# Register reads moved and warming products halved in an attention and mixture-of-experts kernel

### What is the reference?

```python
x = x + attention(layernorm(x)) # x: 4 x 512 tokens of 128, fp32; linear attention, 16 heads, features elu + 1
h = layernorm(x).reshape(2048, 128)
probs = softmax(h @ Wr) # 8 experts
e = argmax(probs)       # one expert for each token
y = gelu(h @ W1[e] + b1[e]) @ W2[e] + b2[e]   # hidden width 512
x = x + max(probs) * y
```

### Which lines change?

In the program of VectorE the two register reads for the later tiles move ahead of the normalisation of tile 6, and one bias step moves behind that of tile 7. In TensorE's program the reads come two tiles earlier and ahead of the transpose. Twenty-six of the warming products become 52 with half the columns. On GpSimd the bounds of the scatters are put into registers once, and two waits trade places.

```diff
-WARM_LAST = (2, 9, 2, 11, 4)
+WARM_LAST = (2, 18, 4, 22, 8)
...
+            last_row = pool.to_reg((E + 1) * REGION - 1)
+            last_token = pool.to_reg(TOK - 1)
+
             def scatter_rows(b, js):
+                pool.wait_ge(prob_s, b + 1)
                 pool.wait_ge(slot_at_s, b + 1)
-                pool.wait_ge(prob_s, b + 1)
...
-                        in_=rows[:, t, :], in_offset=None, bounds_check=(E + 1) * REGION - 1, oob_is_err=False)\
+                        in_=rows[:, t, :], in_offset=None, bounds_check=last_row, oob_is_err=False)\
...
-                    in_=slot[:, i, xs], in_offset=None, bounds_check=TOK - 1, oob_is_err=False)\
+                    in_=slot[:, i, xs], in_offset=None, bounds_check=last_token, oob_is_err=False)\
...
-            normal_rows(EARLY + 1)
-            late(21)
-            dve.wait_ge(b2_in, 16)
-            add_bias(0, biased=False)
-            add_bias(1, biased=False)
-            add_bias(2, biased=False)
-            output_rows(3, biased=False)
-            add_bias(3, biased=False)
-            add_bias(4)
             dve.wait_ge(middle_expert, 1)
             expert += late_values(mybir.EngineType.DVE, EARLY)
             dve.wait_ge(late_expert, 1)
             expert += late_values(mybir.EngineType.DVE, EARLY + MIDDLE)
+            normal_rows(EARLY + 1)
+            late(21)
+            dve.wait_ge(b2_in, 16)
+            for i in range(3):
+                add_bias(i, biased=False)
+            output_rows(3, biased=False)
+            add_bias(3, biased=False)
             normal_rows(EARLY + MIDDLE)
+            add_bias(4)
...
-            def keep_warm(n, dst):
+            def keep_warm(n, dst, cols=BANK):
                 for _ in range(n):
-                    pe.matmul(dst, ones_bf[:, 0:P], ones_bf[:], start=True, stop=True)
+                    pe.matmul(dst[:, 0:cols], ones_bf[:, 0:P], ones_bf[:, 0:cols], start=True, stop=True)
...
-            keep_warm(WARM_LAST[1], warm2_ps)
+            keep_warm(WARM_LAST[1], warm2_ps, BANK // 2)
             scores_T(B - 1)
-            keep_warm(WARM_LAST[2], warm2_ps)
+            keep_warm(WARM_LAST[2], warm2_ps, BANK // 2)
             product_o(B - 1)
             pe.wait_ge(early_expert, 1)
             expert = list(tile_values(mybir.EngineType.PE, expert_a, E - 1))
-            keep_warm(WARM_LAST[3], warm2_ps)
+            keep_warm(WARM_LAST[3], warm2_ps, BANK // 2)
...
-            keep_warm(WARM_LAST[4], warm2_ps)
+            keep_warm(WARM_LAST[4], warm2_ps, BANK // 2)
...
+                if i + 2 == EARLY:
+                    pe.wait_ge(middle_expert, 1)
+                if i + 2 == EARLY + MIDDLE:
+                    pe.wait_ge(late_expert, 1)
+                if late_group(i + 2):
+                    expert += late_values(mybir.EngineType.PE, i + 2)
                 if rows_late:
                     slots_T(i + 2)
-                if i == EARLY:
-                    pe.wait_ge(middle_expert, 1)
-                if i == EARLY + MIDDLE:
-                    pe.wait_ge(late_expert, 1)
-                if late_group(i):
-                    expert += late_values(mybir.EngineType.PE, i)
                 down(i)
```

### What did one profiled run look like?

The page is one execution under the profiler, slowest core; times in us unless marked ns, Lnnn a source line. Parts: engine busy times, 40 slices in busy tenths (PEclk is TensorE's granted clock), DMA queues, the critical chain, the costliest instruction groups (busy, mean ns, idle before and its releaser), DMA issues.

```text
span 101.2 us, 2599 instructions
## 1 busy us (share of the span) xinstructions
PE 88.6 (88%) x700; PEld 76.8 (76%) x700; DVE 70.7 (70%) x322; ACT 57.7 (57%) x179; POOL 56.6 (56%) x100
## 2 busy tenths in 40 slices
PE   4979999999989969998999993999999999999600
PEld 1337978978975868463899892999999999999500
DVE  4889957398789898959799477568668668653400
ACT  3153985756704451656477886475785775776200
POOL 6544928913278488775157238874553653653640
PEclk9999999999999999999999999999999999999998
DMA  2999999991000101134202244544211000010000
GB/s 53 306 318 348 368 308 292 315 299 41 0 27 27 53 27 36 53 73 117 53 23 75 69 98 131 132 124 115 71 32 45 22 10 13 24 32 22 0 0 0
DMA packets 12125, 10.52 MB, mean 104 GB/s; under 512 B 1472, under 2 KB 9920, under 8 KB 12112
## 3 DMA queue, kind: packets, MB, share of 16 engines
q1 hardware_dynamic: 10576, 7.82, 28.6%
q0 software_dynamic: 1248, 2.14, 6.4%
q10 hardware_dynamic: 288, 0.40, 1.2%
HBM read 7.68 MB, written 3.13 MB: 107 GB/s over the span
## 4 chain that ended last, share of the span: by engine, by line
PE 56%; DVE 16%; DMA 7%; issue 7%; ACT 4%; POOL 2%; POOLq 2%; DVEq 2%; SPq 1%; ACTq 0%
PE psum L1331 15%; PE psum L1315 14%; PE psum L1117 4%; DMA slot<-routed_rows 4%; PE psum L1159 4%; DMA routed_rows<-rows,slot_at 3%; DVE sc L727 3%; PE psum L1194 3%; PE psum L1300 2%; DVE zed L723 2%; PE psum L1176 2%; PE psum L1185 2%; PE psum L1137 2%; POOLq L83 2%; DVEq L290 1%
## 5 line engine op out<-in xcount | busy, mean ns | idle before, releaser
L422 POOL DMA_INDIRECT out_dram<-slot x23 | 22.8, 991 | 18.6 <-DVE slot L990 11.8
L612 ACT ACTIVATE hid<-psum,b_sb 128x128 f32<-128x128 f32 x92 | 26.4, 369 | 10.4 <-PE psum L1315 10.4
L1331 PE MATMUL psum<-w_sb,hid 128*128 x184 | 24.3, 276 | 0.6 <-ACT hid L612 0.6
L1315 PE MATMUL psum<-tT,w_st 128*128 128x128 f32 x184 | 24.2, 276 | 0.0
L1331 PEld LDWEIGHTS psum<-w_sb,hid 128*128 128x128 f32 x184 | 22.3, 192 | 0.9 <-issue 0.8
L414 POOL DMA_INDIRECT routed_rows<-rows,slot_at x16 | 16.1, 1006 | 11.4 <-DVE rows L801 3.5
L1315 PEld LDWEIGHTS psum<-tT,w_st 128*128 128x128 f32 x184 | 22.3, 192 | 0.0
L990 DVE SCALAR_TENSOR_TENSOR slot<-psum,slot 128x128 f32<-128x128 f32 x23 | 8.0, 349 | 9.5 <-PE psum L1331 9.4
L1244 PE MATMUL psum<-ones_bf 128*128 128x512 bf16 x39 | 11.2, 430 | 1.5 <-DVE ones_bf L645 1.5
L954 DVE COPY w_st<-w_sb 128x512 f32 x17 | 7.2, 430 | 3.1 <-PE psum L1315 2.1
L961 DVE TENSOR_SCALAR hb<-slot 128x128 f32<-128x128 f32 x21 | 7.1, 337 | 2.6 <-DMA slot<-routed_rows 1.3
(11 more groups left out here) (203 smaller groups left out, 152.0 us busy)
## 6 DMA issues: line engine op xcount, KB each, us to landing
w_sb<-in_W_dram SPq DMA_DIRECT2D x2, 1024.0 KB, 8.7
w_sb<-in_W_dram SPq DMA_DIRECT2D x4, 512.0 KB, 10.0
slot<-routed_rows SPq DMA_DIRECT2D x23, 66.0 KB, 2.0
x_sb<-in_x_dram SPq DMA_DIRECT2D x3, 256.0 KB, 4.5
routed_rows<-pad_rows SPq DMA_DIRECT2D x1, 528.0 KB, 7.3
b_sb<-in_b_dram SPq DMA_DIRECT2D x1, 512.0 KB, 7.8
out_dram<-slot POOLq DMA_INDIRECT x23
w_sb<-in_wcat_dram ACTq DMA_DIRECT2D x1, 264.5 KB, 3.5
```

What stands on the lines that cost most here:

```text
L422: pool.indirect_dma_start(out=out_flat, out_offset=bass.IndirectOffsetOnAxis(ap=slot[:, i, NUMBER:NUMBER + 1].bitcast(U32), axis=0), in_=s ...
L612: act.activation(hid[:, i % 2, c, :], src[:, c * P:(c + 1) * P], ACT.Gelu, bias=b1_sb[:, bass.ds(expert[i] * FC + c, 1)]).then_inc(hid_s, 1)
L1315: last = pe.matmul(dst[:, c * P:(c + 1) * P], w1_st[:, i % W1_RING, c * P:(c + 1) * P], tT[:, i % RING, :], start=True, stop=True)
L1331: last = pe.matmul(y_ps[i % 2][:, 0:D], hid[:, i % 2, c, :], w2_sb[c][:].rearrange("p e d -> p (e d)")[:, bass.ds(expert[i] * D, D)], star ...
```

### How fast was the old version?

| | |
|---|---|
| time, median of 3 runs | 103.46 us (103.38 to 105.11) |
| profiled execution, its own time | 102.99 us |
| its span in the trace | 101.2 us |
| TensorE granted clock, mean | 0.996 |
| PE busy | 88.6 us (88%) |
| DVE busy | 70.7 us (70%) |
| ACT busy | 57.7 us (57%) |
| POOL busy | 56.6 us (56%) |

### Faster or slower?

Change in run time: -2.2%.

| | before | after |
|---|---|---|
| time, median | 103.49 us (10 runs) | 101.10 us (9 runs, 100.82 to 101.37) |
| profiled execution, its own time | 102.99 us | 101.24 us |
| its span | 101.2 us | 99.5 us |

The ratio after to before is 0.978, 95% interval 0.974 to 0.981: 2.3 us faster (1.9 to 2.7).

What follows compares the result with a forecast made beforehand. TensorE was taken to run without a gap from 62.9 us, so earlier delays are paid in full. Gains of 0.8 + 0.6 = 1.4 us, counted as 1.2 us, gave 102.2 us, range 101.4 to 103.3.

Steps and rivals of the forecast that it cites:

- the two gaps of TensorE: TensorE idles 1.02 us before the transpose of slot tile 7 and 0.64 us before the second product of tile 5.
- the step on VectorE's reads: VectorE's moved reads overfill its 1.00 us wait for tile 6's rows by about 0.6 us; tile 7's transpose 0.8 us earlier.
- three terms of the sum: Tile 7's transpose 0.8 us earlier, TensorE's own reads 0.6 us, GpSimd's bound registers a few tens of ns per scatter.
- the three terms: VectorE's register reads before normalising tile 7: 0.45 and 1.02 us in the chain of waits, plus 0.15 us of issue.
- the delay at tile 6: Of VectorE's reads overfilling its wait by about 0.6 us, TensorE feels perhaps 0.2 us at tile 6.
- TensorE's reads: Moved ahead of two transposes, covered by queued earlier products; most of the 0.64 us before tile 5's second product goes.
- GpSimd's registers: Scatter bounds held in a register on GpSimd shave a few tens of ns per scatter.
- The split products: Half-width warming products keep their columns, 430 ns for 512 columns, pipelined; expected cost under 0.2 us.
- the thirty halves: Thirty half-width warming products standing where the kernel's end can feel them; expected cost under 0.2 us.
- the way to slower: Each half product pays its 109 ns weight load unhidden: 3.3 us, giving 105.6 us; slower by over 2% had chance 0.05.

### Why the prediction fell short

The forecast was 102.2 us, with 101.4 us as its lower end; the kernel took 101.1 us. The gain is 2.3 us where 1.2 us was counted. The direction was right, and so were the two gaps of TensorE that the change closes; the step on VectorE's reads failed, and three terms of the sum were sized too small. Of the missing 1.1 us the two traces explain 0.5 us; 0.6 us stays open.

**The main cause of the gain is VectorE's register reads, moved into a wait.** VectorE read the expert numbers of the later slot tiles just ahead of normalising the rows that TensorE needed next, those of tile 7, and so TensorE stood idle before the transpose of that tile. With these reads (and one bias step) moved alone the kernel before became 1.6 us faster (0.9 to 2.3), of 2.3 us for the whole change. With the reads of VectorE and TensorE put back into the changed kernel, 0.9 to 1.0 us of the gain went away. No run separates the bias step (0.35 us) from the reads; but in the trace after the rows of tile 7 are ready at 60.62 us, 0.54 us ahead of their transpose, so the step would have had room there.

**The step that failed: the reads were said to overfill VectorE's wait of 1.00 us for the rows of tile 6 by about 0.6 us, so that the transpose of tile 7 would come 0.8 us earlier.** That added 0.45, 0.15 and 1.02 us in a row, from the end of VectorE's last instruction on. The trace after shows the first read starting at 56.7 us, while VectorE worked until 57.4 us, and the last one over at 58.4 us; the rows of tile 6 were taken at 58.48 us. The engine's sequencer reads registers while queued instructions are still running, so only 1.06 us was idle time of VectorE, about the wait of 1.00 us that it had before, and TensorE came to the hidden products of tile 6 no later (12.28 us after the second slot transpose, 12.30 us before). The trace before showed it already: VectorE's idle time ahead of tile 7 was 1.29 us, less than the 1.62 us of the three terms. In the run with VectorE's part alone the rows of tile 6 landed late, and VectorE's wait of 1.46 us ended with the DMA, the reads being over before.

Measured against the start of the expert stage, the transpose came 1.2 us earlier and not 0.8 us. Of these 0.4 us, 0.2 us is the delay at tile 6 that did not come. The rest is in how a gap was read: eight products in a row are booked for 1.06 us, but the next instruction starts 0.89 us behind their start when nothing holds it, so the idle time of 1.02 us was a loss of 1.18 us.

The Trainium skill, "TensorE: Matmul & The Clock Gate", section "Architectural detail: the array is 16× 32×32, not 1× 128×128", gives queues of 64 instructions to TensorE and 8 to VectorE; the reads that start under running work agree with queues of that kind, and no run here measures their depth.

**TensorE's reads: right in kind, a little small in size.** The 0.64 us of idle time before the second product of tile 5, which the trace put down to ScalarE, was taken for TensorE's own reads. Moving only these closed that gap: the product followed the transpose of tile 7 after 0.23 us and not 0.94 us. The forecast counted 0.6 us, the two traces show 0.79 us. But this gain and VectorE's are not independent: with VectorE's part alone the same distance had already shrunk from 0.94 to 0.44 us, because TensorE, released earlier, read while products were queued. TensorE's part alone brought 0.4 us (between 0.8 us and none), an interval that just holds the 0.7 us of the closed gap.

**GpSimd's registers: mis-sized, "a few tens of ns per scatter", for which no row was named.** Back to back the scatters keep their 0.30 us of distance in both kernels, and there the registers bring nothing. But a scatter that waits for data starts sooner: from VectorE's last write of the last but one tile to its scatter it took 1.14 us before, 0.62 us after, 1.15 us in the changed kernel with the constants put back and 0.62 us in the kernel before with the registers alone. This is on the path that ends the kernel, and the stretch from that write to the end is 0.45 us shorter; the forecast priced the registers by the scatter, not by the one scatter whose wait ends last.

**What was not counted.** Two stretches are longer in the trace after, by 0.37 us each. The second slot transpose comes later; 0.26 us of that is in VectorE's routing steps, held up by GpSimd's scatters (see the last section). In the other six kernels that transpose comes at 47.5 to 48.4 us, with either form of the bounds, so it is not shown that the change costs time there. And TensorE's next read of four values, 1.10 us from 67.8 us on, was not covered in full by the products queued ahead of it: a gap of about 0.27 us ends at 69.26 us, where the kernel before had none behind such a read.

**The split products** were expected to cost under 0.2 us, and no cost shows: with whole products put back the ratio to before was 0.978, the same. In the traces the thirty halves that the forecast had counted are booked for 0.03 us more than the fifteen whole products (2.56 and 1.04 us beside 2.54 and 1.03 us), so the way to slower, 3.3 us of weight loads in the open, did not come.

**Still open: 0.6 us, and the sum of the parts.** The two traces differ by 1.7 us, the times by 2.3 us; the profiled execution of before, at 102.99 us, lay 0.5 us under its median. In VectorE's old order any lateness of the rows of tile 6 goes straight on to tile 7, and among four kernels with that order its wait for them ranged from none to 1.5 us. That the moved reads also soften such late landings would fit this, and was not tested by itself. Nor do the parts add up: the registers alone took 1.0 us off (0.5 to 1.6), but on top of the moved reads only about 0.2 us more can be seen. In the old order TensorE's idle time before tile 7 was 1.02 and 1.05 us in the two traces with constants and 0.24 and 0.39 us in the two with registers, as tile 6 waited less for its rows. So registers and moved reads may shorten the same gap, which closes only once. One trace of each kernel does not show that the registers bring those rows sooner: with registers and moved reads VectorE still waited 1.01 us in one.

### What carries over to other kernels?

Look at where each engine's register reads stand: in these traces a read takes 0.5 to 1.1 us, counts as no busy time, and is free as far as it runs under queued work or inside a wait for a DMA that has to be waited for anyway. An idle time whose named releaser ended long before may be the engine's own sequencer; look for its read between the two instructions. Price a gap by the start times around it, not by the idle time shown. What GpSimd has to do between a wait and its DMA cost nothing here in a stream of DMAs, and 0.5 us at the last one that waits.

### What did the hardware show beside?

GpSimd's scatter holds up VectorE's small tensor-scalar steps when they begin in its second half. One such step in the early routing and the scatter it ran beside, before (timeline):

```profile
41.60 0.97 POOL L414 DMA_INDIRECT routed_rows<-rows,slot_at  x1 [0.30 <-issue]
...
42.05 0.17 DVE L931 TENSOR_SCALAR take_incl<-incl_a 128x24 f32<-128x24 f32 x1
```

And after:

```profile
41.67 0.97 POOL L417 DMA_INDIRECT routed_rows<-rows,slot_at  x1 [0.31 <-issue]
...
42.22 0.43 DVE L934 TENSOR_SCALAR take_incl<-incl_a 128x24 f32<-128x24 f32 x1
```

Before, the step takes 0.17 us in the middle of a scatter. After, it takes 0.43 us and ends within 0.01 us of the scatter's end (42.65 beside 42.64 us); a later step (`expert_a`) takes 0.32 us instead of 0.17 us and ends with its scatter too (43.91 us). All four kernels with the registers show these lengths to 0.01 us, all four with constants 0.17 us. From the routing's first step to the first tiles' start table VectorE took 3.74 us before and 4.00 us after.

The registers act here through the place in the scatter alone: with them the scatters run 0.1 us earlier against VectorE's steps. The two steps begin 0.45 and 0.30 us after the scatter's start before, and 0.55 and 0.65 us after it (the second one late by the first) in the changed kernel. The kernel before, with constants, holds up a step too that begins 0.52 us into a scatter, to the scatter's end at 37.63 us (a step of this line takes 0.17 us away from scatters):

```profile
36.66 0.97 POOL L414 DMA_INDIRECT routed_rows<-rows,slot_at  x1 [0.30 <-issue]
...
37.18 0.45 DVE L748 TENSOR_SCALAR ve<-rows 128x4 f32<-128x4 f32 x1
```

And in the kernel with the registers alone a step that begins 0.13 us into a scatter passes in 0.18 us; the same step begins 0.62 us into one in the changed kernel, and takes 0.35 us there:

```profile
55.52 0.97 POOL L417 DMA_INDIRECT routed_rows<-rows,slot_at  x1 [0.30 <-issue]
...
55.65 0.18 DVE L1055 TENSOR_SCALAR again<-short_b 128x18 f32<-128x18 int32 x1
```

In the eight traces the routing's steps of this kind that begin up to 0.50 us into a scatter take 0.15 to 0.21 us, and those that begin from 0.55 us on end with it; in between both occur.

The Trainium skill, "SBUF — State Buffer", section "SBUF: two separate sides", calls the port pair that VectorE (in some of its modes) and GpSimd share an exclusive lock held for a whole instruction; the steps that end with the scatter agree with that, those that pass through its first half do not, and no run here shows when in a scatter such a lock would be taken.

The order of the two waits ahead of the row scatters matters too, but only with the registers: in the last batch, from VectorE's last step for the rows to the first scatter, it took 1.04 us before, 1.00 us with the new order and constants, 0.97 us with registers and the old order, and 0.64 us with both.
